# Two node phases of a graph network as written-out pipelines on one Trainium2 core

## The diff under test

Both node phases become written-out pipelines, without loops.

In `node_mean` a slot holds work of several steps: the transposes of the raw sums of step s+1, the product by `W_l` of step s, the transposes of the normalized rows of step s-3 and the outputs of step s-4. The division by the degree moves behind the product (`part`), its reciprocals are made once. Normalization goes by `ln_measure` and `ln_relu`. `x` has three buffers, the sum `x1` four, tables and residual two; `prod` and `turned` in PSUM serve both products and both transposes in turn. The scores are kept with the table in one tile (`tabw`). The residual's copy out of PSUM moves from ScalarE to VectorE, the clearing of `acc` from VectorE to GpSimd, and loads of `x` from GpSimd's queue to SP's.

In `node_gat` all denominators are made at once ahead of the steps; two steps form a pair, with one Sqrt for both. The unit is formed in place in `acc`: division, residual, then max(c, 0) + x and min(exp(c), 1), one more than elu, a shift that normalization removes; `node_out` takes it off with `lnb - 1`. The loop edge's logit is made by TensorE: leaky_relu(z) is 0.2 z + relu(0.8 z), so it is `h` times `low` (0.2 of the weights times `att`) plus `leaky` times `attc`, each a column of one PSUM tile; `sums` is z by the added weights `both`. GpSimd's queue reloads the tables from the phase's start, and the phase `load_d` goes away.

```diff
+            def join(i):
+                dve.wait_ge(s["prod"], MEAN_SUM[i])
+                nc.vector.tensor_tensor(part[:, :, :], blocks(prod_all), along(rdeg[:, i * NB:(i + 1) * NB], P), ALU.mult
+                                        ).then_inc(s["scaled"], 1)
+                dve.wait_ge(s["scaled"], i + 1)
+                dve.wait_ge(s[f"x_in{i % 3}"], 16 * (i // 3 + 1))
+                if i >= 4:
+                    dve.wait_ge(s[f"x_out{i % 4}"], 16 * (i // 4))
+                nc.vector.tensor_tensor(x1[:, i % 4], x[:, i % 3], part[:, :, :], ALU.add).then_inc(s["summed"], 1)
...
+            def keep_res(i):
+                dve.wait_ge(s["prod"], MEAN_RES[i])
+                if i >= 2:
+                    dve.wait_ge(s[f"out{i % 2}"], 32 * (i // 2))
+                nc.vector.tensor_copy(res[:, i % 2], blocks(prod_all)).then_inc(s["resd"], 1)
...
+            pool.wait_ge(s["turned"], MEAN_TURN_A[NR - 1])
+            pool.wait_ge(s["wa"], 3)
+            nc.gpsimd.memset(k.acc[:, :], 0.0).then_inc(s["cleared"], 1)
...
+                if real(slot + 1):
+                    i = slot + 1
...
+                if real(slot):
+                    i = slot
...
+                    if i >= 1:
+                        pe.wait_ge(s["scaled"], i)
+                    if i >= 5:
+                        pe.wait_ge(s["resd"], i - 4)
...
+                if real(slot - 3):
+                    i = slot - 3
+                    pe.wait_ge(s["hn"], NB * (i + 1))
...
+                if real(slot - 4):
+                    i = slot - 4
+                    pe.wait_ge(s["copied"], MEAN_TURN_H[i])
...
+                    if i >= 1:
+                        pe.wait_ge(s["tab_in"], 2 * i)
+                        pe.wait_ge(s["resd"], i)
+                    pe.wait_ge(s["scaled"], min(i + 5, NR))
...
+            idx, loc, row, ends = k.tables_dram
+            pool.dma_start(k.idx[:, :], idx).then_inc(s["tables"], 16)
+            pool.dma_start(k.loc[:, :], loc).then_inc(s["tables"], 16)
+            pool.dma_start(k.blockrow[:, :], row).then_inc(s["tables"], 16)
+            pool.dma_start(k.tilerow[:, :], ends).then_inc(s["tables"], 16)
+            pool.wait_ge(s["tables"], 64)
...
+            def pre(i):
+                nc.vector.tensor_tensor(acc_at(k, i).rearrange("p b (h d) -> p b h d", d=HD),
+                                        acc_at(k, i).rearrange("p b (h d) -> p b h d", d=HD),
...
+                dve.wait_ge(s["divided"], i + 1)
+                dve.wait_ge(s[f"res_in{i % 3}"], 16 * (i // 3 + 1))
+                nc.vector.tensor_tensor(acc_at(k, i), acc_at(k, i), res[:, i % 3], ALU.add).then_inc(s["pre"], 1)
...
+            def grow(i):
...
+                nc.vector.scalar_tensor_tensor(acc_at(k, i), acc_at(k, i), 0.0, x[:, i % 3], ALU.max, ALU.add
+                                               ).then_inc(s["grown"], 1)
+                dve.wait_ge(s["grown"], i + 1)
+                nc.vector.scalar_tensor_tensor(acc_at(k, i), em[:, i % 2], 1.0, acc_at(k, i), ALU.min, ALU.add
+                                               ).then_inc(s["x1"], 1)
+                dve.wait_ge(s["x1"], i + 1)
+                for b in range(NB):
+                    nc.vector.bn_stats(st[:, i % 2, b, :], acc_at(k, i)[:, b, :]).then_inc(s["lstat"], 1)
...
+            for p in range(PAIRS + 1):
+                if p < PAIRS:
+                    pre(2 * p)
+                if p >= 1:
+                    scale(p - 1)
+                if p < PAIRS:
+                    pre(2 * p + 1)
+                    grow(2 * p)
+                    grow(2 * p + 1)
+                    spread(p)
...
+            def exp(i):
+                act.wait_ge(s["pre"], i + 1)
+                if i >= 2:
+                    act.wait_ge(s["x1"], i - 1)
+                nc.scalar.activation(em[:, i % 2], acc_at(k, i), ACT.Exp).then_inc(s["expd"], 1)
...
+            def relu(i):
+                if i >= 1:
+                    act.wait_ge(s["turned"], i)
+                act.wait_ge(s["nrm"], i // 2 + 1)
...
+            def results(i):
+                act.wait_ge(s["sides"], i + 1)
+                if i >= 2:
+                    act.wait_ge(s[f"out{i % 2}"], 16 * (i // 2))
+                nc.scalar.copy(tab[:, i % 2], blocks(pv)).then_inc(s["tabbed"], 1)
+                nc.scalar.copy(k.xr[:, i * (NB * P):(i + 1) * (NB * P)], rv).then_inc(s["righted"], 1)
+                act.wait_ge(s["zmm"], i + 1)
+                if i >= 1:
+                    act.wait_ge(s["own"], i)
+                nc.scalar.activation(leaky[:, :], zv, ACT.Relu, scale=0.8).then_inc(s["leaky"], 1)
...
+            for p in range(PAIRS + 2):
+                if 1 <= p <= PAIRS:
+                    act.wait_ge(s["var"], p)
+                    nc.scalar.activation(sd[:, (p - 1) % 2, 1, :], sd[:, (p - 1) % 2, 0, :], ACT.Sqrt).then_inc(s["std"], 1)
+                if p >= 2:
+                    results(2 * p - 3)
+                if p < PAIRS:
+                    exp(2 * p)
+                    exp(2 * p + 1)
+                if 1 <= p <= PAIRS:
+                    relu(2 * p - 2)
+                    copy(2 * p - 2)
+                    relu(2 * p - 1)
+                    copy(2 * p - 1)
+                    results(2 * p - 2)
...
+            def sums(i):
+                if i >= 1:
+                    pe.wait_ge(s["leaky"], i)
+                for c0, n in HALVES:
+                    ins = nc.tensor.matmul(zv[:, c0:c0 + n], both[:, :], hT[:, i % 2, c0:c0 + n], start=True, stop=True)
+                ins.then_inc(s["zmm"], 1)
+
+            def own_logits(i):
+                pe.wait_ge(s["leaky"], i + 1)
+                for b in range(NB):
+                    c = i * NB + b
+                    nc.tensor.matmul(own[:, c:c + 1], hT[:, i % 2, b * P:(b + 1) * P], low[:, :], start=True, stop=False)
+                    ins = nc.tensor.matmul(own[:, c:c + 1], leaky[:, b * P:(b + 1) * P], attc[:, :], start=False, stop=True)
+                ins.then_inc(s["own"], 1)
+
+            pe.wait_ge(s["top"], 1)
...
+            for p in range(PAIRS):
+                if p >= 1:
+                    own_logits(2 * p - 1)
+                turn(2 * p)
+                turn(2 * p + 1)
+                sides(2 * p)
+                sums(2 * p)
+                sides(2 * p + 1)
+                own_logits(2 * p)
+                sums(2 * p + 1)
+            own_logits(NR - 1)
...
+            once(nc.vector.tensor_scalar(lnb[:, :], lnb[:, :], -1.0, None, ALU.add))
...
-    move_tables(nc, k, "load_d", False)
```

More of the change, by code:

```diff
@@ L1419, in _ @@
             dve.wait_ge(s["counts"], 2)
-def node_mean(nc, k, t):
[L1425 to L1432, removed]
-        wl, wrp = sb("wl", [P, P]), sb("wrp", [P, P])
[L1434 to L1438, removed]
+MEAN_SLOTS = range(-1, NR + 5)
@@ new lines, in places @@
+def places(*offsets):
+    at, n = [[0] * NR for _ in offsets], 0
+    for slot in MEAN_SLOTS:
+        for where, off in zip(at, offsets):
+            if 0 <= slot + off < NR:
+                n += 1
+                where[slot + off] = n
+    return at
+MEAN_TURN_A, MEAN_TURN_H = places(1, -3)
+MEAN_SUM, MEAN_RES = places(0, -4)
+def node_mean(nc, k, t):
+    with phase(nc, "nmean", "w wa cols x_in0 x_in1 x_in2 turned copied prod scaled summed tab_in hx resd "
+               "out0 out1 x_out0 x_out1 x_out2 x_out3 moved row top last cleared " + LN_SEMS) as (block, s, sb, ps):
+        x, x1 = sb("x", [P, 3, NB, P]), sb("x1", [P, 4, NB, P])
+        part, h = sb("part", [P, NB, P]), sb("h", [P, 2, NB, P])
+        aT, hT = sb("aT", [P, 2, NB * P]), sb("hT", [P, 2, NB * P])
+        st, mv, sd = sb("st", [P, 2, NB, 6]), sb("mv", [P, 2, NB, 2]), sb("sd", [P, 2, 4, NB])
+        wide = P + 2 * HEADS
+        tabw, res = sb("tabw", [P, 2, NB, wide]), sb("res", [P, 2, NB, P])
+        hx = sb("hx", [P, BLOCKS, 2 * HEADS])
+        wl, wrp = sb("wl", [P, P]), sb("wrp", [P, P])
+        wcat = sb("wcat", [P, wide])
+        av, prodw = sb("av", [P, 2, P]), sb("prodw", [P, 2, P])
+        rdeg = sb("rdeg", [P, BLOCKS])
+        own = sb("own", [P, BLOCKS, HEADS])
@@ L1482, in _ @@
+            for d in range(2):
+                sp.wait_ge(s[f"out{d}"], 32 * (NR // 2))
+            for d in range(4):
+                sp.wait_ge(s[f"x_out{d}"], 16 * len(range(d, NR, 4)))
+            sp.wait_ge(s["moved"], 1)
+            sp.dma_start(k.table_gat[(BLOCKS - 1) * P:NP, D:W], hx[:, BLOCKS - 1, 0:HEADS]).then_inc(s["last"], 16)
+            sp.wait_ge(s["last"], 16)
         @blk.vector
@@ L1499, in _ @@
[L1499 to L1517, removed]
@@ new lines, in relu, with copy @@
+            def relu(i):
+                if i >= 1:
+                    act.wait_ge(s["turned"], i)
+                act.wait_ge(s["nrm"], i // 2 + 1)
+                for b in range(NB):
+                    c = i % 2 * NB + b
```

(24 more changed lines are left out.)

355 lines of the change are left out of this document (190 added, 165 removed).

## The program it belongs to

```python
x = x + mean(h[src] by dst) @ W_l + b_l + h @ W_r          # layer 2, mean
h = relu(layer_norm(x))
H = h @ W                                                   # layer 3, attention, 4 heads of 32
s = exp(leaky_relu(H_s[src] + H_t[dst]) - max)
agg = sum over edges of s / (sum of s + 1e-8) * H[dst], by src
x = x + elu(agg + h @ residual_projection)
h = relu(layer_norm(x))                                     # layer 4, attention again
m = h[src] @ W_l + h[dst] @ W_r;  logit = leaky_relu(m) @ att   # with a loop edge at every node
```

## Baseline

| | us |
|---|---|
| median of 3 runs | 14665.32 |
| lowest and highest | 14664.19, 14668.44 |
| the profiled execution itself | 14698.09 |
| its span in the trace | 14696.3 |
| mean granted TensorE clock | 0.768 of full speed |

### Profiler output for the unedited kernel

How to read it: one execution, slowest core, us unless ns; L and a number is a source line. 1 busy time by engine, 2 the same in 40 slices (tenths; PEclk the granted TensorE clock), 3 DMA queues, 4 the chain that set the end, 5 groups by cost and what they waited for, 6 DMA issues and landing times. The chain is left out here.

```text
span 14696.3 us, 204272 instructions
## 1 busy us (share of the span) xinstructions
PE 9341.1 (64%) x58309; PEld 8645.5 (59%) x58309; DVE 7347.8 (50%) x16058; ACT 4277.7 (29%) x8385; POOL 9433.8 (64%) x10256
## 2 busy tenths in 40 slices
PE   2666666666666666666444444677776288888682
PEld 2655665655665555554444443577775288888681
DVE  5333334333334333334544443555555477777776
ACT  4222223222223222233533221122222122222351
POOL 1777773777773777762777770577775077777672
PEclk7788888888777888886555555677787589999896
DMA  2333332333332333322222222222222133333462
GB/s 68 106 106 106 106 105 75 106 106 106 106 98 81 106 106 105 106 79 71 53 53 53 53 53 65 53 55 55 55 55 57 50 107 107 106 107 106 138 174 78
DMA packets 776792, 1278.84 MB, mean 87 GB/s; under 512 B 193237, under 2 KB 365305, under 8 KB 775199
## 3 DMA queue, kind: packets, MB, share of 16 engines
q0 software_dynamic: 309888, 653.01, 17.7%
q1 hardware_dynamic: 465860, 613.17, 13.9%
HBM read 1087.70 MB, written 177.73 MB: 86 GB/s over the span
## 5 line engine op out<-in xcount | busy, mean ns | idle before, releaser
L1167 POOL DMA_INDIRECT gine_rows<-table,idx x4692 | 4435.9, 945 | 1973.9 <-issue 1429.4
L1205 PE MATMUL gine_bond<-gine_w,gine_edge 128*128 128x128 f32 x11712 | 2093.9, 335 | 2168.3 <-ACT gine_edge L1184 2167.6
L1205 PEld LDWEIGHTS gine_bond<-gine_w,gine_edge 128*128 128x128 f32 x11712 | 1818.9, 237 | 2394.9 <-ACT gine_edge L1184 2331.2
L1221 DVE TENSOR_TENSOR gine_msg<-gine_rows,gine_bond 128x512 f32<-128x512 f32 x1464 | 1003.8, 686 | 2382.5 <-PE gine_bond L1205 2366.8
L1288 POOL DMA_INDIRECT mean_rows<-table,idx x1564 | 1490.0, 953 | 813.0 <-issue 813.0
L1120 PE MATMUL gine_seg<-gine_msg,gine_hot 128*128 128x128 f32 x11712 | 2003.5, 329 | 0.0
L1184 ACT COPY gine_edge<-gine_ring 128x512 f32 x1464 | 899.9, 615 | 3621.0 <-SPq L1151 3552.5
L1120 PEld LDWEIGHTS gine_seg<-gine_msg,gine_hot 128*128 128x128 f32 x11712 | 1890.5, 245 | 0.0
L1949 POOL DMA_INDIRECT acc<-table,idx x1564 | 1482.2, 948 | 562.5 <-issue 476.2
L1629 POOL DMA_INDIRECT gat_rows<-table_gat,idx x1564 | 1480.9, 947 | 489.1 <-issue 489.1
L1120 PE MATMUL mean_seg<-mean_msg,mean_hot 128*128 128x129 f32 x3904 | 918.4, 414 | 1032.2 <-issue 926.1
(11 more groups left out here) (423 smaller groups left out, 15578.8 us busy)
## 6 DMA issues: line engine op xcount, KB each, us to landing
gine_ring<-in_edge_t SPq DMA_DIRECT2D x1173, 256.0 KB
rows_dram<-acc SPq DMA_DIRECT2D x391, 256.0 KB
xr<-rows_dram SPq DMA_DIRECT2D x391, 256.0 KB
gine_rows<-table,idx POOLq DMA_INDIRECT x4692
mean_rows<-table,idx POOLq DMA_INDIRECT x1564
gat_rows<-table_gat,idx POOLq DMA_INDIRECT x1564
acc<-table,idx POOLq DMA_INDIRECT x1564
table<-mlp_z SPq DMA_DIRECT2D x42, 448.0 KB, 3.6
```

The costliest lines, as they stand in the source:

```text
L1167: pool.indirect_dma_start(rows[:, q, u, :], None, k.table, bass.IndirectOffsetOnAxis(ap=k.idx[:, g * G + u:g * G + u + 1], axis=0)).then_i ...
L1205: ins = nc.tensor.matmul(bond[:, n % 2, u * P:(u + 1) * P], edge[:, n % 3, u * P:(u + 1) * P], w[:, :], start=True, stop=True)
L1221: nc.vector.tensor_tensor(msg[:, st % 4], rows[:, ds(slot, 1)].rearrange("p a u f -> p (a u) f"), bond[:, st % 2, :].rearrange("p (u f) -> ...
```

## Forecast, written ahead of the run

No engine was taken as the bound: each waits for another, so time is one step's chain, 14 times over. Savings of 254 us (mean phase) and 230 (attention phase) gave 14665 - 484 = 14181 us, range 14130 to 14310.

## Measured

Run time went down by 3.4%.

The changed kernel takes 14169.03 us (median, 14160.30 to 14181.43) against 14665.86: a ratio of 0.9662, 95% interval 0.9645 to 0.9678, 497 us less. The forecast was 14181.

A forecast was written before the change was run, and what follows sets the result against it.

The forecast's parts named there:

- start: Mean phase, before its first slots: work starts as in the old kernel, at 8870 on the timeline.
- filling: Mean phase: four first slots bound by VectorE at 5.3 us, plus first products and weight columns, 29 us.
- ten slots: Mean phase, its steady part: ten slots of 9.0 us each, 90 us.
- draining: Mean phase: four last slots at ScalarE's 5.3 us each, 21 us.
- tail: Mean phase, its end: falls from 23.2 us to 10, losing the 10.84 us of L1533 and some waits.
- the logits' 0.91: Clock share of the logits stage, taken for mean slots: 18% of the time at TensorE's low level.
- the ring: Mean slots: VectorE and TensorE take turns on one PSUM tile, setting 8.4 us a slot at the high clock level.
- The load's drain: Attention phase: a rule adds 1.38 us to each table load; the sum instead used the profile row's 1.28 per load.
- Low clock: Rival, both node phases: gaps around ScalarE's turns hold TensorE at 1.2 GHz; 14292 us, chance 0.13.
- Transfers: Rival, mean phase: moving 1.83 MB a slot becomes the bound, 13.3 us a slot; 14253 us, chance 0.10.
- ScalarE alone: Rival, attention phase: ScalarE's own work, 17.6 us a pair, is the only bound; 14092 us, chance 0.05.
- Late instructions: Rival, both phases: written-out code gets its instructions too late, so the kernel is slower; at 36 us a step 14763, chance 0.02.

The follow-up runs named there:

- the two undone runs: Changed kernel with one node phase put back to the old function: mean layer 14433.91 us, ratio 0.9842; attention layer 14404.40 us, ratio 0.9822.
- the run with the other form: Changed kernel with two short VectorE operations of the mean phase written with two inputs, same values: the mean phase took 148.4 us, 7.2 less.

## Review

### Why the prediction was right

**Place and sum: right.** 484 forecast, 503 by the stretches, 497 by the medians; the two undone runs split it as forecast, 265 and 235 against 254 and 230.

**Mean phase, term by term** (forecast, measured): start 17.5, 14.8; filling 29, 32.2 (to the fifth L1510 at 8870.08); ten slots 90, 82.3; draining 21, 19.2; tail 10, 7.1. The mis-sized term is the ten slots, which take 76.1 without the stall. Some 6 of these 14 us are the clock: I took the logits' 0.91 and mixed 8.4 with 13.0, but TensorE never fell to the low level in the steady slots, though it pauses about half a microsecond twice in each. The rule of the Trainium skill, TensorE: Matmul & The Clock Gate, section A second HAM failure mode, did not act there; in the attention loop, with pauses of up to 3.7 us, the clock does go to and fro, at 0.69. Most of the other 8 us is the ring, 7.81 instead of 8.4 a slot: VectorE's small operations and waits were put at 1.2 and took 0.65.

**The memset: wrong.** I had it cost nothing under the last slots; it cost some 6 us, over half of what it took uncovered. I looked for time on GpSimd's queue and not for what VectorE and GpSimd can't do at once.

**Attention phase: right in size.** Pair 30.3, measured 29.8; first normalization 42.5 us behind the edges' end, measured 38.4 (11022.28); saving 230, measured 237. The chain ran in the order that was priced, own logits and sums in it, but its terms missed both ways: from the first normalization to the first products it took 10.0 us for 10.7, those products 3.9 for 4.9, the second sums, at the low level, 3.3 for 1.5. That they cancel to half a microsecond is partly luck. And beside the load, Exp and the first normalization, which end at 11114.13, TensorE works on own logits from 11108.39 to 11114.38, which the sum does not have there (timeline, TensorE):

```profile
11108.39 0.59 PE L2055 MATMUL ngat_z<-ngat_low,ngat_hT 128*128 128x1 f32 x2 [1.01 <-ACT ngat_leaky L2002]
...
11114.38 1.74 PE L2029 MATMUL ngat_turned<-ident,ngat_h 128*128 128x128 f32 x7
...
11133.89 3.33 PE L2048 MATMUL ngat_z<-ngat_hT,ngat_both 128*128 128x512 f32 x4
```

What the forecast did not ask is whether own logits and sums had to be there: that part of the change cost some 38 us, as the run without it shows.

**The reload: half right.** Hidden, but worth 4 us of the 8, since it shares the phase's head with the first loads.

**The load's drain: the row was right.** The Trainium skill, ScalarE: Activation LUTs, section What ACT_TABLE_LOAD costs, adds 1.38 us to each load. Here the load stands right behind ScalarE's own work, which was the case could not show, and there is 1.28 and nothing more.

**Rivals.** Low clock: excluded in the mean slots (1.00); the attention loop ran at 0.69, near the 0.75 that the forecast has there. Transfers: excluded by the run without a quarter of them. ScalarE alone: it waited 35 us of the phase for products and was busy 102.54 of 190. Late instructions: TensorE got 435 matmuls and 433 weight loads in 60 us, over 14 per us, where the forecast needed 12.

### What to carry to other kernels

Price a chain of turns engine by engine, including each hand-over, and the unrolled loop comes out close: here the attention phase was forecast 3% too long and the mean phase 8%. Then ask of every piece of the chain whether another engine could do it outside. Moving work to the engine with the most idle time helps only if that idle time isn't the next link's wait: TensorE's own logits stood between two ScalarE steps, while VectorE had 124 of 190 us free. And work laid under another engine's is free only if the two can run at once, which depends on the form of each operation.

### What was not expected of the hardware

A write-only memset on GpSimd held a one-input VectorE operation on 128x7 numbers (TENSOR_SCALAR) for 4.24 us, while statistics, passes over 128x896 with two inputs, short two-input operations, and in the run with the other form a one-input reciprocal and a copy out of PSUM, ran beside it at their usual time. A matmul with one moving column (L2055, L2056) came every 0.22 us at the high level, as one with 128 columns does, so 28 of them a pair cost as much as 28 products (timeline of the changed kernel, TensorE):

```profile
11104.01 0.36 PE L2055 MATMUL ngat_z<-ngat_low,ngat_hT 128*128 128x1 f32 x2
11104.23 0.36 PE L2056 MATMUL ngat_z<-ngat_attc,ngat_leaky 128*128 128x1 f32 x2
...
11123.19 0.39 PE L2040 MATMUL ngat_right<-ngat_wr,ngat_hT 128*128 128x128 f32 x2
11123.41 0.39 PE L2038 MATMUL ngat_prod<-ngat_wl,ngat_hT 128*128 128x128 f32 x2
```
